# Expert tiles in two lists: 13 full tiles of the first five chunks, then 26 from the final counts

### Which function is being tuned?

```python
# scan layer
delta = softplus(x @ Wd + bd); dbar = mean(delta, -1)
h_t = h_(t-1) * (1 - dbar_t) + dbar_t * Bt_t * sigmoid(mean(A, 0))   # 16 states, over 1024 steps
x = layernorm(x + (sum(hs * Ct, -1) * x) @ Wo + bo)
# experts
logits = x @ gate_w.T; sel = argmax(logits, -1); rw = sigmoid(max(logits, -1))
for e in range(8):
    xs = x * (rw * (sel == e))[:, None]
    out += (xs @ w_up[e].T) * silu(xs @ w_gate[e].T) @ w_down[e].T
x = layernorm(x + out)
```

### Which lines change?

The kernel makes two lists. The first is made by VectorE at the end of step 6, from the counts of the first five chunks, and holds 13 tiles that these chunks have filled. SyncE loads them once the scatters of five chunks have landed. The work that remained for the last two chunks (routing, norm, ranks, destinations, final counts, second list) is put between the tile steps 0 to 5 as `drain(t)` on VectorE, and into tile steps 1 and 2 on ScalarE and TensorE. The second list of 26 tiles comes from the final counts; SyncE alone stores all pads, ahead of the loads of the second list. GpSimd still issues the last chunks' scatters before any output store. The exponential of the last chunk's router weight becomes a power on GpSimd, so that ScalarE's silu table can be loaded earlier. The rings of loaded tiles and of results grow to 20 and 16, the statistics get six group buffers, the lags are other ones, the last groups hold 3, 2, 1 and 1 tiles, the down product has two PSUM slots in place of three, and the six warm-up products ahead of the tiles are gone. The chunk loop, whose looped part was empty, is written out.

```diff
...
     REGION = TILES + 1
     R1, RX = 2, 4
-    RF, RP, RO, RT = 12, 8, 4, 4
-    GROUP = 4
-    GROUPS = -(-ST // GROUP)
-
-    RES_LAG, NMR_LAG, OUT_LAG = 4, 5, 9
+    RF, RP, RO, RT = 20, 16, 4, 4
+    GROUP, RG = 4, 6
+    CUT = 5
+    NA = CUT * NB - (E - 1)
+    SB = ST - NA
+
+    RES_LAG, NMR_LAG, OUT_LAG = 3, 7, 10
     ctx = ExitStack()
     with ctx:
...
+        sizes = [GROUP] * 8 + [3, 2, 1, 1]
+        firsts = [sum(sizes[:g]) for g in range(len(sizes))]
...
             sp.dma_start(wz[:, :, 0:G0], wdbc.rearrange("(k p) n -> p k n", p=P)).then_inc(wz_loaded, 16)
             sp.dma_start(wo_f[:, :, :], wo.rearrange("(k p) n -> p k n", p=P)).then_inc(wo_loaded, 16)
             load_x(Step(0, 0, R1))
-            run_steps(sp, load_chunk, 1, *LOOP1, CH + 1, R1)
-
-            pad_regions(sp, range(0, E // 2))
-
+            for n in range(1, CH + 1):
+                load_chunk(Step(0, n, R1))
+
+            def load_tiles(first, last):
+                for n in range(first, last):
+                    at = nc.s_assert_within(sp.value_load(source[0:1, n:n + 1]), 0, E * REGION,
+                                            skip_runtime_bounds_check_because="a sum of counts, cut off at the tile of empty rows")
+                    if n >= RF:
+                        sp.wait_ge(x2p_ready, n - RF + 1)
+                        sp.wait_ge(tok_ready, group(n - RF)[0] + 1)
+                    sp.dma_start(fr[:, n % RF, :], sorted_rows.rearrange("(t p) r -> t p r", p=P)[bass.ds(at, 1), :, :].rearrange("t p r -> p (t r)"))\
+                      .then_inc(fr_loaded[n % RF], 16)
             sp.wait_ge(source_ready, 1)
+            scattered(sp, CUT)
+            load_tiles(0, NA)
+
+            pad_regions(sp, range(E))
+            sp.wait_ge(source_ready, 2)
             sp.wait_ge(pads_stored, 16 * E)
             sp.wait_ge(empty_stored, 16)
-            for s in range(R1):
-                sp.wait_ge(rows_scattered[s], 16 * NB * CH // R1)
-
-            for n in range(ST):
-                at = nc.s_assert_within(sp.value_load(source[0:1, n:n + 1]), 0, E * REGION,
...
                     act.activation(fout[:, old % RO, :], x2p[:, old % RP, :], ACT.Identity, bias=fnm[:, half, i:i + 1],
                                    scale=frs[:, half, i:i + 1]).then_inc(fout_ready, 1)
+            final = Step(0, CH - 1, R1)
             for t in range(-1, ST + OUT_LAG):
                 ffn_step(t)
+                if t in (1, 2):
+                    normalize(final, range((t - 1) * NB // 2, t * NB // 2))
         @block.gpsimd
         def _(pool):
...
+                    scatter(p2)
+
+            for n in range(-1, CH - 1):
+                step(Step(0, n, R1))
+
+            last, last_1, last_2 = (Step(0, CH - 1 - i, R1) for i in range(3))
+            rstd_of(last_1)
+            scatter(last_2, range(0, 1))
+            logits_of_products(last)
+            scatter(last_2, range(1, NB))
+            rstd_of(last)
+            scatter(last_1, range(0, 1))
+            pool.wait_ge(euler_ready, 1)
+            pool.wait_ge(rw_t_ready, CH)
+            pool.wait_ge(rw_1_ready, CH - 2)
+            pool.tensor_tensor(rw_e[:, last.slot, :], euler[:, :], rw_t[:, last.slot, :], ALU.pow).then_inc(rw_pow_ready, 1)
+            scatter(last_1, range(1, NB))
+            scatter(last)
...
-                std, old = t - NMR_LAG, t - OUT_LAG
+                std, old = t - RES_LAG - 1, t - OUT_LAG
...
             def route_logit(k):
                 dve.wait_ge(rstd_ready, k.n + 1)
                 dve.wait_ge(top_ready, k.n + 1)
-                dve.tensor_tensor(rw_t[:, k.slot, :], top[:, k.slot, :], rstd[:, k.slot, :], ALU.mult).then_inc(rw_t_ready, 1)
+                if k.n == CH - 1:
+                    wait(dve, rw_exp_ready, k.n - 1)
+                    dve.scalar_tensor_tensor(rw_t[:, k.slot, :], top[:, k.slot, :], -1.0, rstd[:, k.slot, :], ALU.mult, ALU.mult).then_inc(rw_t_ready, 1)
+                else:
+                    dve.tensor_tensor(rw_t[:, k.slot, :], top[:, k.slot, :], rstd[:, k.slot, :], ALU.mult).then_inc(rw_t_ready, 1)
             def route_cand(k):
                 dve.wait_ge(top_ready, k.n + 1)
...
                        .then_inc(earlier_ready, 1)
             def router_weight_1(k):
-                dve.wait_ge(rw_exp_ready, k.n + 1)
+                if k.n == CH - 1:
+                    dve.wait_ge(rw_pow_ready, 1)
+                else:
+                    dve.wait_ge(rw_exp_ready, k.n + 1)
                 dve.tensor_scalar_add(rw_1[:, k.slot, :], rw_e[:, k.slot, :], 1.0).then_inc(rw_1_ready, 1)
...
+            def count_tiles(base):
+
+                link(dve.tensor_scalar(tiles_i[:, :], tiles_i[:, :], P.bit_length() - 1, None, ALU.logical_shift_right))
+                link(dve.tensor_copy(tiles_f[:, :], tiles_i[:, :]))
+                link(dve.tensor_tensor(tiles_f[:, :], tiles_f[:, :], base[:, :], ALU.subtract))
+                link(dve.tensor_tensor_scan(tiles_in[:, :], ones[:, 0:E], tiles_f[:, :], 0.0, ALU.mult, ALU.add))
+
+            per_tile = "p (a e) -> p a e"
+
+            def list_past(first, last):
+
+                n = last - first
+                link(dve.tensor_tensor(past[:, first:last, :], tile_no[:, 0:n].rearrange("p (t a) -> p t a", a=1).broadcast_to([1, n, E]),
+                                       tiles_in[0:1, :].rearrange(per_tile, a=1).broadcast_to([1, n, E]), ALU.is_ge))
+                link(dve.tensor_tensor(past_gap[:, first:last, :], past[:, first:last, :], gap[0:1, :].rearrange(per_tile, a=1).broadcast_to([1, n, E]), ALU.mult))
+
+            def list_sources(first, last, numbers):
+                link(dve.reduce_sum(source_f[:, first:last], past_gap[:, first:last, :], X_AXIS))
+                link(dve.tensor_tensor(source_f[:, first:last], source_f[:, first:last], numbers, ALU.add))
+                dve.tensor_scalar(source[:, first:last], source_f[:, first:last], float(E * REGION), None, ALU.min).then_inc(source_ready, 1)
+
+            def list_experts(first, last):
+                link(dve.reduce_sum(expert_f[:, first:last], past[:, first:last, :], X_AXIS))
+                dve.tensor_scalar(expert[:, first:last], expert_f[:, first:last], float(E - 1), None, ALU.min).then_inc(expert_ready, 1)
+
+            def list_full_tiles():
+
+                count_tiles(region)
+                link(dve.tensor_scalar(gap[:, :], tiles_f[:, :], -1.0, float(REGION), ALU.mult, ALU.add))
+                list_past(0, NA)
+                list_sources(0, NA, tile_no[:, 0:NA])
+                list_experts(0, NA)
+
+            def leave_out_listed():
+
+                link(dve.tensor_scalar(taken_in[:, :], tiles_in[:, :], float(NA), None, ALU.min))
+                dve.tensor_copy(taken[:, 0:1], taken_in[:, 0:1]).then_inc(taken_ready, 1)
+                dve.tensor_tensor(taken[:, 1:E], taken_in[:, 1:E], taken_in[:, 0:E - 1], ALU.subtract).then_inc(taken_ready, 1)
+                dve.wait_ge(taken_ready, 2)
+                dve.tensor_tensor(rest_base[:, :], region[:, :], taken[:, :], ALU.add).then_inc(taken_ready, 1)
+                dve.tensor_tensor(rest_gap[:, 0:E - 1], taken[:, 1:E], taken[:, 0:E - 1], ALU.subtract).then_inc(taken_ready, 1)
+                dve.tensor_scalar(rest_gap[:, E - 1:E], taken[:, E - 1:E], -1.0, None, ALU.mult).then_inc(taken_ready, 1)
+                dve.tensor_scalar(rest_no[:, :], tile_no[:, 0:SB], taken[0:1, 0:1], None, ALU.add).then_inc(taken_ready, 1)
+                dve.wait_ge(taken_ready, 6)
+
+            def count_rest():
+                dve.tensor_copy(ends_i[:, :], ps[:, 7, ENDS:ENDS + E]).then_inc(ends_i_ready, 1)
+                link(dve.tensor_scalar(tiles_i[:, :], ps[:, 7, ENDS:ENDS + E], float(P - 1), None, ALU.add))
+                count_tiles(rest_base)
+                link(dve.scalar_tensor_tensor(gap[:, :], rest_gap[:, :], float(REGION), tiles_f[:, :], ALU.add, ALU.subtract))
+
             def split_here(k):
                 return k.within(1, CH)
...
                 front, back = f.within(0, CH), k.within(0, CH)
                 if split_here(ff):
                     split_hi(ff)
+                if p2.n == CUT - 1:
+                    dve.wait_ge(ranks_ready, CUT)
...
                     router_weight(p1)
                 if back:
                     variance_eps(k)
+                if k.n == CUT + 1:
...
             link(dve.tensor_scalar_add(sig_a[:, 1:2], sig_a[:, 0:1], 1.0))
             link(dve.reciprocal(sig_a[:, 0:1], sig_a[:, 1:2]))
             dve.tensor_scalar(batch_sel[:, :], batch_sel[:, :], sig_a[:, 0:1], None, ALU.mult).then_inc(setup_dve, 1)
-            run_steps(dve, step, -1, *LOOP1, CH + 2, R1)
-
-
-
-            link(dve.tensor_scalar(tiles_i[:, :], ps[:, 0, 0:E], float(P - 1), None, ALU.add))
-            link(dve.tensor_scalar(tiles_i[:, :], tiles_i[:, :], P.bit_length() - 1, None, ALU.logical_shift_right))
```

(156 more changed lines are left out.)

26 lines of the change are left out of this document (12 added, 14 removed).

### What does the profiler show before the change?

The page is one execution under the profiler, slowest core; times in us unless marked ns, Lnnn a source line. Parts: engine busy times, 40 slices in busy tenths (PEclk is TensorE's granted clock), DMA queues, the critical chain, the costliest instruction groups (busy, mean ns, idle before and its releaser), DMA issues.

```text
span 199.7 us, 3998 instructions
## 1 busy us (share of the span) xinstructions
PE 150.0 (75%) x896; PEld 134.8 (68%) x896; DVE 125.6 (63%) x529; ACT 113.8 (57%) x373; POOL 108.4 (54%) x133
## 2 busy tenths in 40 slices
PE   3579999999999999432203999999999999980000
PEld 3579999999999999422203788888888888840000
DVE  4840566898988988769650037758666966775000
ACT  2301568687888887914420354677786777763300
POOL 4403000525888787887872000476867687678850
PEclk9999999999999999955555799999999999998555
DMA  5999995899998927532393560443553544211100
GB/s 202 202 148 383 278 310 203 229 215 249 297 272 268 269 81 174 118 120 79 117 266 71 152 166 2 108 141 111 151 159 99 181 138 133 90 75 79 79 32 0
DMA packets 20794, 32.17 MB, mean 161 GB/s; under 512 B 3103, under 2 KB 15649, under 8 KB 20772
## 3 DMA queue, kind: packets, MB, share of 16 engines
q1 hardware_dynamic: 14416, 17.78, 30.2%
q0 software_dynamic: 4560, 12.62, 22.4%
q10 hardware_dynamic: 1796, 1.52, 4.5%
HBM read 18.11 MB, written 10.53 MB: 143 GB/s over the span
## 4 chain that ended last, share of the span: by engine, by line
PE 48%; POOL 18%; issue 14%; DMA 6%; DVE 6%; ACT 3%; POOLq 1%; SPq 1%; ACTq 0%; DVEq 0%
PE ps L966 17%; PE ps L853 12%; POOL sorted_rows L448 11%; PE ps L958 9%; PE ps L946 4%; POOL rstd L424 3%; PE ps L953 3%; DMA wz<-in_wdbc 2%; POOL out L467 2%; DMA sorted_rows<-rows,dest 1%; DMA out<-fout,token 1%; DVE wz_hi L519 1%; PE ps L858 1%; DVE x1p L586 1%; DMA fr<-sorted_rows 1%
## 5 line engine op out<-in xcount | busy, mean ns | idle before, releaser
L467 POOL DMA_INDIRECT out<-fout,token x39 | 38.7, 992 | 18.5 <-issue 8.5
L966 PE MATMUL ps<-w_gu,fxt 128*128 x156 | 40.1, 380 | 0.0
L448 POOL DMA_INDIRECT sorted_rows<-rows,dest x32 | 33.9, 1058 | 11.0 <-issue 10.7
L966 PEld LDWEIGHTS ps<-w_gu,fxt 128*128 128x128 f32 x156 | 29.4, 190 | 4.0 <-issue 0.2
L361 ACT ACTIVATE fout<-x2p,fnm,frs 128x256 f32<-128x256 f32 x39 | 22.8, 592 | 8.8 <-DVE fnm L798 6.5
L791 DVE SCALAR_TENSOR_TENSOR hid<-ps,fr,silu_g 128x128 f32<-128x128 f32 x39 | 13.6, 348 | 20.4 <-ACT silu_g L355 20.4
L958 PE MATMUL ps<-w_dn,hidt 128*128 x78 | 24.5, 395 | 0.2 <-issue 0.2
L355 ACT ACTIVATE silu_g<-ps,fr 128x128 f32<-128x128 f32 x39 | 14.3, 368 | 17.3 <-PE ps L966 17.3
L284 ACT ACTIVATE az<-ps 128x256 f32<-128x256 f32 x32 | 12.0, 381 | 20.5 <-PE ps L858 20.5
L462 POOL TENSOR_TENSOR frs<-fve,minus_half 128x4 f32<-128x4 f32 (+1 forms) x10 | 10.3, 1031 | 19.0 <-DVE fve L818 18.8
L344 ACT ACTIVATE fxt<-ps 128x256 f32<-128x256 f32 x39 | 14.5, 372 | 9.0 <-PE ps L946 9.0
(11 more groups left out here) (145 smaller groups left out, 366.3 us busy)
## 6 DMA issues: line engine op xcount, KB each, us to landing
fr<-sorted_rows SPq DMA_DIRECT2D x39, 129.0 KB, 2.3
xts<-in_xt SPq DMA_DIRECT2D x8, 512.0 KB, 6.8
xbo<-in_x SPq DMA_DIRECT2D x8, 512.0 KB, 7.4
xbo<-bo_rows POOLq DMA_DIRECT2D x8, 512.0 KB, 7.3
w_gu<-in_wgu SPq DMA_DIRECT2D x8, 256.0 KB
w_dn<-in_wdn SPq DMA_DIRECT2D x8, 128.0 KB
sorted_rows<-empty_row ACTq DMA_DIRECT2D x5, 129.0 KB, 4.9
out<-fout,token POOLq DMA_INDIRECT x39, 2.4
```

The costliest lines, as they stand in the source:

```text
L448: pool.indirect_dma_start(sorted_rows[:, :], bass.IndirectOffsetOnAxis(dest[:, p2.slot, b:b + 1], axis=0), rows[:, p2.slot, b, :], None).t ...
L467: pool.indirect_dma_start(out[:, :], bass.IndirectOffsetOnAxis(token[:, half, i:i + 1], axis=0), fout[:, old % RO, :], None, bounds_check= ...
L966: mm = pe.matmul(ps[:, h, 0:2 * F], fxt[:, cur % RT, kc, :], w_gu[:, bass.ds(experts[cur], 1), kc, :].rearrange("p a n -> p (a n)"), start ...
```

### How fast was the old version?

| what | before |
|---|---|
| median of three runs | 201.26 us (200.46 to 201.41) |
| profiled execution, its own time | 201.98 us |
| span in the profile | 199.7 us |
| TensorE busy | 150.0 us (75%) |
| VectorE busy | 125.6 us (63%) |
| ScalarE busy | 113.8 us (57%) |
| GpSimd busy | 108.4 us (54%) |
| granted TensorE clock, 85 to 111 us | 0.50 |
| granted TensorE clock, 130 to 170 us | 1.00 |
| last chunk's `s_tok` copied by VectorE | 89.5 us |
| first transposes of a tile | 110.9 us |
| last down product of a tile starts | 179.1 us |
| start of the last indirect store | 191.95 us |

### What happened to the run time?

The kernel now needs 4.3% less time.

The changed kernel takes 192.91 us (median of 4 runs, 191.69 to 194.07) against 201.33 us before: a ratio of 0.9567, with a 95% interval of 0.9472 to 0.9662, so 8.4 us less. The forecast was 189.3 us, with a range of 184 to 195 us. The profiled execution took 192.5 us and its span is 190.8 us (before: 201.98 and 199.7 us), so the two spans differ by 8.9 us where the medians differ by 8.4 us.

A forecast was written before the change was run, and what follows sets the result against it. TensorE was taken as full once tiles begin, GpSimd as second limit. Tiles start 18 us earlier, some 6 us are given back, the last store ends near 181 us in place of 192.9: 201.3 less 12 is 189.3 us, range 184 to 195.

The forecast's parts named there:

- The start of the tiles: First expert tiles on TensorE: start once the fifth chunk's rows have landed, at 93 us, about 18 us earlier.
- What the drain takes: First six tile steps: VectorE's drain work makes them about 2.7 us each in place of 1.7, some 6 us given back.
- The first store: GpSimd's first output store: comes ten steps in, at about 117 us, after its scatters are issued until about 110 us.
- the stretch of the stores: GpSimd from first to last store: 39 stores and 12 groups' powers take about 63 us, ending near 181 us.
- the second limit: GpSimd after TensorE: store 0.99 us, issue 0.30 us, a group's power 1.03 us more, about 1.58 us a tile.
- The way to a slower kernel: TensorE's clock stays 0.50 through 13 tiles, costing about 22 us, ending near 205 us; slower by over 0.5%: chance 0.04.
- The second list: Loads of the second list's tiles: should be loaded by about 115 us, before TensorE asks for it.

### Why was the prediction right, and where 3.6 us went?

The main cause of the gain is the early start of the first 13 tiles. With the two lists alone, and the tile pipeline left as it was, the kernel took 187.93 us, 13.7 us less than the 201.63 us of the kernel before. The other half of the change, new lags, rings and last groups, took part of that back: alone on the old kernel it measured 206.07 us, 4.8 us slower (1.3 us of it a later start of the tiles that the edit doesn't explain). Together they measured 192.91 us, 8.4 us less than 201.33. The forecast was 12 us less, 189.3 us with a range from 184 to 195 us. The last store ends 3.0 us later than it said, and the other 0.6 us lie between one profiled execution and the medians.

**The start of the tiles.** The prediction had them begin when the fifth chunk's rows have landed, near 93 us, about 18 us earlier. They began at 94.60 us in place of 110.92, 16.3 us earlier. The size is right and a little too good, but the path was another. The first load was issued at 90.0 us, and loads in this stretch landed 2.0 to 3.6 us after their issue. TensorE waited for something else: it did the ranks of the seventh chunk from 93.54 to 94.7 us, and those began just after VectorE had written that chunk's choice of experts (93.44 us). ScalarE had four normalisations and a table load until 95.4 us. The prediction named one cause of VectorE's being late, that the first list delays the last scan by 2 to 3 us, but left it out of its sum; the last chunk's `s_tok` was copied at 91.12 us in place of 89.53, 1.6 us later. That the end hangs on this start was shown by a delay: when the first loads waited for a sixth chunk, the tiles began 8.1 us later and the kernel took 199.37 us, 6.5 us more.

**What the drain takes.** The prediction gave back 6 us in the first six tiles, 2.7 us each in place of 1.7, all for VectorE's work. From the first gate and up product to the one of the seventh step the changed kernel took 14.3 us (95.91 to 110.25), the one before 10.5 us (112.11 to 122.61): 3.8 us over seven steps. Less than half of that can be VectorE's drain. The first two steps took 4.85 us in place of 2.38, with TensorE never idle from 96 us on: its clock was 0.50, so four gate and up products took 2.07 us in place of 1.13, and from 99.55 to 100.37 us it did the last chunk's ranks. By these rows the ranks are 0.8 us and the half clock an estimated 1.7 us of the 3.8. The other five steps took 9.49 us in place of 8.12, which leaves 1.4 us for VectorE. The drain between the tiles is worth having: with all of it in front of them the kernel took 197.63 us, 4.7 us more than with it between them.

**The first store.** Predicted near 117 us, measured 118.47 us. The prediction's 24 us from the start of the tiles to this store came out at 23.9 us, and that was luck: it had ten steps of 23.0 us in it (six of 2.7 and four of 1.7), and they took 19.2 us (95.91 to 115.13), while the way into the first gate and up product and the way from the tenth step's product through silu, factor and normalisation to the store took 1.3 and 3.3 us, for which it had 1 us. Against the kernel before, 6.2 us lie between the 16.3 and the 10.1 us by which the tiles and the first store moved: 3.8 us the seven steps above, 1.6 us the one step more of lag, and the remaining 0.8 us mostly the wait for the norm factor. GpSimd, whose scatters were over at 109.0 us, idled before that store.

**The step that failed: the stretch of the stores.** The prediction named GpSimd as the second limit and let it set the pace from the first store on, with 39 stores and 12 powers in about 63 us where they took 64 before, so that the last store ends near 181 us (117 and 63 make 180; 181 needs the 64). It ended at 184.0 us, 3.0 us later: 1.5 us from the later first store and 1.5 us from a stretch of 65.5 us. Until 163 us GpSimd was not the limit; only over the last 14 stores was it, with at most 0.4 us of idle time before any instruction. ScalarE waited 0.49 us in each group for a norm factor that VectorE makes in the same step, and its next copy and TensorE waited behind it, so that four tiles took 7.13 us in place of 6.94. The old pace was itself no pace of GpSimd's work alone: there the power stood in the factor's own step, VectorE waited 1.34 us for it in a group, and ScalarE waited for the factor too (6.5 us in 9 waits). With the factor made one step earlier, and nothing else changed, four tiles took 6.58 us and the kernel 188.67 us, 4.2 us less. The prediction read the new lags only as one step's delay of the first store and never set the step in which the factor is made (7 steps after a tile) against the one in which it is used (10 steps after the group's first tile, which is three steps ahead of its last). 10 less 3 is 7: no slack.

**The way to a slower kernel.** The granted clock was feared to stay at 0.50 through the 13 tiles, at a cost of 22 us. It was 0.50 from 87 to 99 us, 0.67 from 99 to 100 us and 1.00 after, with TensorE busy in all 10 us of 97 to 107 us. So the fear came true for the first two tiles, at the estimated 1.7 us above, and the prediction's sum had nothing for it. In the kernel before, the warm-up products ran for 2.90 us right ahead of the tiles, and the clock was 1.00 from 112 us, when the first gate and up product began (112.11); no run puts them back into the changed kernel. The Trainium skill, "TensorE: Matmul & The Clock Gate", Part 1, says that the array idles at 1.2 GHz and that sustained activity releases it to 2.4 GHz. The trace agrees: TensorE was busy for 0.58 of the 5 us from 87 to 92 us, at 0.50, and the clock rose after it had been at work without a pause from 96 us. With the drain in front of the tiles, TensorE was busy for 2.39 of the 5 us from 97 to 102 us, and the clock was still 0.50 from 102 to 107 us.

**The second list.** It was expected to be loaded by 115 us, before TensorE asks for it. Its loads went out from 113.3 us and landed 2.0 to 2.4 us later, so it came slightly late, at no cost: from the eighth tile on (110.25 us) TensorE's gate and up products follow each other every 1.6 us past the thirteenth tile, but for one gap of 2.27 us, in which ScalarE waits for the norm factor.

What stays open is how the 4.8 us of the new tile pipeline divide. The 4.2 us of the earlier factor can't be set against them: that edit also took the stretch of the stores to 61.1 us, 2.1 us below the 63.2 us of the old pipeline with two lists, and the whole kernel then took 188.67 us, about as much as that one's 187.93. The larger rings and the small last groups weren't tried by themselves. Nor were the power in place of the last exponential with the earlier table load, the pads on SyncE and the missing warm-up products: they are part of the 13.7 us that the two lists brought without the new lags.

### What carries over to other kernels?

Where a sorted stage waits for counts that only the last chunk completes, look for full tiles that earlier chunks already fix: here 13 of 39 tiles covered the last chunk's routing, and the end moved by four fifths of what the start moved (12.4 of 15.5 us). Put the remaining routing between those tiles rather than ahead of them. And when lags are changed, write down for each value the step in which it is made and the step of its first use, per group as well as per tile: equal numbers cost every engine behind the one that waits, each time round (here 0.55 us for each group of four tiles, 7.13 against 6.58). Do so for each link of the chain: the old lags left the factor a step, but put the power that it needs into its own step. And look at the granted clock where the work now begins: work that starts earlier can start at half speed, as the first two tiles did here.

### What did the runs show of the hardware?

The price of the power on GpSimd depends on its width even at a few columns. In the changed kernel's end:

```profile
162.26 1.05 POOL L486 TENSOR_TENSOR frs<-fve,minus_half 128x4 f32<-128x4 f32 x1
...
167.15 0.88 POOL L486 TENSOR_TENSOR frs<-fve,minus_half 128x3 f32<-128x3 f32 x1
...
170.73 0.73 POOL L486 TENSOR_TENSOR frs<-fve,minus_half 128x2 f32<-128x2 f32 x1
...
172.72 0.59 POOL L486 TENSOR_TENSOR frs<-fve,minus_half 128x1 f32<-128x1 f32 x1
```

Each column adds about 0.15 us to some 0.44 us, so four last tiles in two groups of one and one of two cost GpSimd 0.59 + 0.59 + 0.73 us where one group of four costs 1.05 us.

A store's landing, 2.4 us before and 2.5 us after by the page, is what ScalarE waits for with four result buffers at the end (7.4 us in 7 waits, from 170.95 us on). GpSimd never idles over 0.4 us in that stretch, so no store there comes late by these waits. The Trainium skill, "DMA: Bandwidth & Descriptors", section "Anatomy of one DMA" for the GpSimd path, puts such a DMA at about 2.0 us and its bytes over 436 GB/s; for 128 rows of 1,024 bytes that makes an estimate of 2.3 us, and the measured 2.4 to 2.5 us lie close to it.
